# An LSTM, a quantized FFN, an RNN and a mixture of experts in one kernel: weight pieces turned a step later, loads waited for by pieces, biases ahead of the weights, four places for the halves of x2, empty expert units first

### What does this kernel compute?

```python
def lstm(x, h0, Wx, Wh, b):                 # layer 0, carried over t
    a = x[:, t] @ Wx + b + h @ Wh           # 4 gates of 256
    i, f, o = sigmoid(...); g = tanh(...)
    c = f * c + i * g;  h = o * tanh(c)

def ffn0(x):                                # 256 -> 768 -> 256
    # w: quantized to 4 bits in blocks of 32 columns; activations by their global maximum
    up, gate = qdq(x @ w_up.T), qdq(x @ w_gate.T)
    return qdq(qdq(gate * sigmoid(gate)) * up) @ w_down.T

def rnn(x, h0, Wx, Wh, b):                  # layer 1, carried over t
    h = tanh(h @ Wh + x[:, t] @ Wx + b)

def moe(flat):                              # 4096 tokens, 8 experts, top 2, one shared expert
    w = top2(softmax(flat @ router_w + router_b))
    return gelu(flat @ sw1 + sb1) @ sw2 + sb2 + sum_e w[:, e] * (gelu(flat @ rw1[e] + rb1[e]) @ rw2[e] + rb2[e])

x = x + ffn0(lstm(x, cond, ...))
x = x + moe(rnn(x, cond, ...))
```

### Which lines change?

Five things are changed. In turns of one weight piece the transpose moves from step 4 to step 5, the high half from 5 to 6 and the low half from 6 to 7. The load of the gate weights is issued ahead of the last chunk of x, and ScalarE and VectorE wait for the later chunks of x and for the up weights only ahead of turns 2 and 4. VectorE splits both biases ahead of the weights' low halves, and TensorE does the bias products and 14 transposes of the identity into a bank that is not read, and then waits for the weights. The first four halves of x2 have places of their own, where two pairs were used in turn; SyncE waits for the third and fourth transposes ahead of a load that overwrites their places. The table of units is turned by `lead`, the number of empty units, with four more steps: the empty units come first and the routed ones last.

```diff
@@ -62,7 +62,7 @@
 LATE = PIECES // 2 - 4
-PIECE_AT = {1: ((0, 2, 4, 4, 5, 6),), 2: ((0, 1, 2, 3, 3, 4), (4, 5, 6, 7, 7, 8))}
+PIECE_AT = {1: ((0, 2, 4, 5, 6, 7),), 2: ((0, 1, 2, 3, 3, 4), (4, 5, 6, 7, 7, 8))}
@@ -192,8 +192,9 @@
-        x2h = [tmp[:, 2048 + 512 * i:2304 + 512 * i].bitcast(F16) for i in range(2)]
-        x2l = [tmp[:, 2304 + 512 * i:2560 + 512 * i].bitcast(F16) for i in range(2)]
+        X2_AT = (2048, 2560, 3072, 3584)
+        x2h = [tmp[:, at:at + 256].bitcast(F16) for at in X2_AT]
+        x2l = [tmp[:, at + 256:at + 512].bitcast(F16) for at in X2_AT]
@@ -297,15 +298,19 @@
         CONSTS = 9
-        PREP_X = 17
+        PREP_B, PREP_X = 15, 19
         PREP0 = 21
...
         ROUTE_STEPS = 26
-        TABLE_STEPS = 16 + HALVES
+        lead, turned, real = spare[:, 1570:1571], spare[:, 1572:1572 + UNITS], spare[:, 1612:1612 + UNITS]
+        TABLE_STEPS = 4 + 16 + HALVES
         OUT0 = 16
...
          C_T1, C_T2, C_T3, C_T4, C_R) = range(20)
+
+        def x2_slot(n):
+            return n if n < 4 else n % 2
@@ -366,8 +371,8 @@
             turn_x(4)
+            sp.dma_start(wn[:, 0:IT, :], a["L0_ffn_w_gate"].rearrange("(q p) c -> p q c", p=P)).then_inc(d_ffn[0], 16)
             load_x(4)
-            sp.dma_start(wn[:, 0:IT, :], a["L0_ffn_w_gate"].rearrange("(q p) c -> p q c", p=P)).then_inc(d_ffn[0], 16)
             turn_x(5)
@@ -409,10 +414,13 @@
             for n in range(PAIRS):
+                if n == RNN_FROM:
+                    for early_ in (2, 3):
+                        sp.wait_ge(d_x2[early_], 32)
                 if n >= RNN_FROM - 1 and n - RNN_FROM + 1 < EARLY_PARTS:
...
                 sp.wait_ge(x2_lo, n + 1)
-                for dst, src in ((xh_t, x2h[n % 2]), (xl_t, x2l[n % 2])):
+                for dst, src in ((xh_t, x2h[x2_slot(n)]), (xl_t, x2l[x2_slot(n)])):
                     sp.dma_start_transpose(dst[:, 2 * n:2 * n + 2, :, :].rearrange("p j k c -> p (j k) c"),
@@ -618,9 +626,12 @@
-            pe.wait_ge(prep_v, PREP_X)
+            pe.wait_ge(prep_v, PREP_B)
             biases(1)
             biases(0)
+            for _ in range(14):
+                pe.transpose(ps[:, 7, 0:P], ident[:, :], ident[:, :])
+            pe.wait_ge(prep_v, PREP_X)
             pe.wait_ge(x_turned[0], 16)
@@ -1005,9 +1016,12 @@
             lstm_turn(0, ())
-            for c in range(3, len(X_CHUNKS) - 1):
-                act.wait_ge(d_x[c], 32)
-            with act.Fori(1, 1 + LATE) as i:
+            lstm_turn(1, (0,))
+            act.wait_ge(d_x[3], 32)
+            with act.Fori(2, 4) as i:
+                lstm_turn(i, (i - 1,))
+            act.wait_ge(d_x[4], 32)
+            with act.Fori(4, 1 + LATE) as i:
                 lstm_turn(i, (i - 1,))
@@ -1068,9 +1082,10 @@
                 act.wait_ge(x2_new, n + 1)
-                if n >= 2:
-                    act.wait_ge(d_x2[(n - 2) % 4], 32 * ((n - 2) // 4 + 1))
-                act.activation(x2h[n % 2], xn[:, 2 * n:2 * n + 2, :].rearrange("p t c -> p (t c)"), ACT.Copy).then_inc(x2_hi, 1)
+                if n >= 4:
+                    past = n - 4 if n < 6 else n - 2
+                    act.wait_ge(d_x2[past % 4], 32 * (past // 4 + 1))
+                act.activation(x2h[x2_slot(n)], xn[:, 2 * n:2 * n + 2, :].rearrange("p t c -> p (t c)"), ACT.Copy).then_inc(x2_hi, 1)
@@ -1255,15 +1270,16 @@
+            dve.wait_ge(d_b, 16 * 10)
+            dve.wait_ge(prep_v, 10)
+            bias(bhi0, brow0, braw0, nlow0)
+            assert n_prep == PREP_B
+            bias(bhi1, brow1, braw1, nlow1)
             for i, (hi, lo, raw, scale) in enumerate(w0_parts()):
...
                 if i == 1:
-                    dve.wait_ge(d_b, 16 * 10)
-                    dve.wait_ge(prep_v, 10)
-                    bias(bhi0, brow0, braw0, nlow0)
                     assert n_prep == PREP_X
-            bias(bhi1, brow1, braw1, nlow1)
             assert n_prep == PREP0
@@ -1329,8 +1345,10 @@
             dve.wait_ge(d_ffn[0], 16)
+            with dve.Fori(1, 4) as i:
+                lstm_turn(i, (i - 1,))
             dve.wait_ge(d_ffn[1], 16)
-            with dve.Fori(1, 1 + LATE) as i:
+            with dve.Fori(4, 1 + LATE) as i:
                 lstm_turn(i, (i - 1,))
@@ -1464,7 +1482,7 @@
                 dve.wait_ge(x2_hi, n + 1)
-                dve.tensor_tensor(x2l[n % 2], tiles, x2h[n % 2], ALU.subtract).then_inc(x2_lo, 1)
+                dve.tensor_tensor(x2l[x2_slot(n)], tiles, x2h[x2_slot(n)], ALU.subtract).then_inc(x2_lo, 1)
@@ -1635,7 +1653,10 @@
-                row(dve.tensor_tensor(reached, unit.unsqueeze(2).broadcast_to([P, UNITS, E]),
+                row(dve.tensor_scalar(lead, end[:, E - 1:E], -1.0, float(UNITS), ALU.mult, ALU.add))
+                row(dve.tensor_scalar(turned, unit, lead, float(UNITS), ALU.is_lt, ALU.mult))
+                row(dve.scalar_tensor_tensor(out=turned, in0=turned, scalar=lead, in1=unit, op0=ALU.subtract, op1=ALU.add))
+                row(dve.tensor_tensor(reached, turned.unsqueeze(2).broadcast_to([P, UNITS, E]),
                                       end.unsqueeze(1).broadcast_to([P, UNITS, E]), ALU.is_ge))
@@ -1644,10 +1665,11 @@
                 row(dve.tensor_copy(unit_i[:, 0, :], unit_f[:, 0, :]))
-                row(dve.scalar_tensor_tensor(out=unit_i[:, 2, :], in0=unit_f[:, 0, :], scalar=float(E), in1=unit_f[:, 1, :],
-                                             op0=ALU.is_lt, op1=ALU.mult))
-
-                row(dve.scalar_tensor_tensor(out=unit_f[:, 0, :], in0=unit_f[:, 0, :], scalar=REGION / UROWS, in1=unit,
+                row(dve.tensor_scalar(real, unit_f[:, 0, :], float(E), None, ALU.is_lt))
+                row(dve.scalar_tensor_tensor(out=unit_i[:, 2, :], in0=unit_f[:, 1, :], scalar=lead, in1=real,
+                                             op0=ALU.add, op1=ALU.mult))
+
+                row(dve.scalar_tensor_tensor(out=unit_f[:, 0, :], in0=unit_f[:, 0, :], scalar=REGION / UROWS, in1=turned,
                                              op0=ALU.mult, op1=ALU.add))
```

### What did one profiled run look like?

The page is one execution under the profiler, slowest core; times in us unless marked ns, Lnnn a source line. Parts: engine busy times, 40 slices in busy tenths (PEclk is TensorE's granted clock), DMA queues, the critical chain, the costliest instruction groups (busy, mean ns, idle before and its releaser), DMA issues.

```text
span 958.5 us, 28303 instructions
## 1 busy us (share of the span) xinstructions
PE 841.3 (88%) x10512; PEld 640.2 (67%) x10513; DVE 623.4 (65%) x1378; ACT 503.7 (53%) x985; POOL 214.8 (22%) x179
## 2 busy tenths in 40 slices
PE   4789988897799777789787998999898999999993
PEld 4778888887344233234376887777666888888883
DVE  5557666677744699979975755655753565656562
ACT  4546555564544699868764644666642232323230
POOL 1000000000000000000000000576474466556655
PEclk9999999999899999989988999999999999999997
DMA  6941010111000000000004456343547578777864
GB/s 173 162 85 23 16 22 16 23 26 34 1 0 1 0 1 0 0 1 0 0 6 94 112 127 165 114 149 104 181 119 183 78 102 108 99 96 107 100 90 50
DMA packets 122062, 66.31 MB, mean 69 GB/s; under 512 B 90865, under 2 KB 115844, under 8 KB 121990
## 3 DMA queue, kind: packets, MB, share of 16 engines
q1 hardware_dynamic: 106094, 42.01, 21.4%
q0 software_dynamic: 15856, 23.27, 13.3%
q10 hardware_dynamic: 40, 0.01, 0.0%
HBM read 19.20 MB, written 28.27 MB: 50 GB/s over the span
## 4 chain that ended last, share of the span: by engine, by line
PE 62%; DVE 19%; ACT 9%; issue 6%; DMA 2%; SPq 1%; DVEq 1%; POOL 0%; POOLq 0%; ACTq 0%
PE ps L661 12%; PE ps L890 11%; PE ps L907 11%; PE ps L587 6%; PE ps L687 6%; PE ps L781 4%; PE ps L767 3%; PE ps L703 3%; DVE maxes L1395 3%; PE ps L723 2%; ACT big L963 2%; ACT big L957 2%; DVE cstate L1276 2%; DVE big L1279 2%; DVE big L1415 2%
## 5 line engine op out<-in xcount | busy, mean ns | idle before, releaser
L534 POOL DMA_INDIRECT out<-tmp,wt_l x78 | 124.7, 1599 | 95.5 <-issue 55.5
L1175 ACT ACTIVATE tmp<-ps,b_t 128x256 f32<-128x256 f32 x156 | 65.5, 471 | 146.8 <-PE ps L890 146.8
L661 PE MATMUL ps<-xh,wt_h 128*128 (+1 forms) x288 | 111.7, 388 | 31.8 <-DVE maxes L1395 23.5
L488 POOL MEMSET wt_l<- 128x532 f16 x1 | 0.5, 541 | 583.3 <-PE ps L687 583.3
L587 PE MATMUL ps<-big 128*128 128x64 f16 x3072 | 102.7, 194 | 19.0 <-DVE big L1284 15.0
L587 PEld LDWEIGHTS ps<-big 128*128 128x128 f16 x3072 | 95.8, 98 | 28.3 <-DVE big L1284 23.9
L890 PE MATMUL ps<-big 128*128 128x256 f16 x936 | 110.4, 275 | 4.0 <-issue 3.2
L661 PE MATMUL ps<-xl,wt_h 128*128 (+1 forms) x288 | 111.4, 387 | 0.0
L661 PE MATMUL ps<-xh,wt_l 128*128 (+1 forms) x288 | 111.3, 386 | 0.0
L1395 DVE TENSOR_REDUCE maxes<-big x72 | 87.6, 1220 | 35.5 <-ACT big L1035 28.7
L907 PE MATMUL ps<-big 128*128 x936 | 108.4, 273 | 0.0
(11 more groups left out here) (236 smaller groups left out, 1598.3 us busy)
## 6 DMA issues: line engine op xcount, KB each, us to landing
tmp<-in_L_ffn_rw SPq DMA_DIRECT2D x16, 512.0 KB
out<-xn SPq DMA_DIRECT2D x16, 256.0 KB, 4.9
rows<-wt_l POOLq DMA_DIRECT2D x1, 1862.0 KB, 10.8
xn<-in_x SPq DMA_DIRECT2D x2, 768.0 KB, 9.3
out<-tmp,wt_l POOLq DMA_INDIRECT x78, 3.8
big<-in_L_cond_Wx SPq DMA_DIRECT2D x1, 1024.0 KB, 5.4
big<-in_L_cond_Wh SPq DMA_DIRECT2D x1, 1024.0 KB, 7.5
xn<-in_x SPq DMA_DIRECT2D x2, 512.0 KB, 6.6
```

Source lines behind the costliest of these rows:

```text
L534: pool.indirect_dma_start(out[:, :], bass.IndirectOffsetOnAxis(dst_i[:, at:at + 1], 0), yr[u][:, h * D:(h + 1) * D], None, bounds_check=T ...
L661: mm = pe.matmul(o, w[:, piece, k * P:(k + 1) * P], r[x][:, k, :, :], start=n == 0, stop=n == 5)
L1175: ins = act.activation(hfr[u % 2][:, ht * UROWS:(ht + 1) * UROWS], ps[:, 2 * (u % 2) + b, (ht % 2) * UROWS:(ht % 2 + 1) * UROWS], ACT.Gelu ...
```

### How long did it take before?

| | |
|---|---|
| median of 3 runs | 961.03 us (958.5 to 961.13) |
| profiled execution | 960.19 us, its span 958.5 us |
| mean granted TensorE clock | 0.969 |
| TensorE busy | 841.3 us, 88% |
| VectorE busy | 623.4 us, 65% |
| ScalarE busy | 503.7 us, 53% |
| GpSimd busy | 214.8 us, 22% |
| chain that ended last | TensorE 62%, VectorE 19%, ScalarE 9%, issue 6%, DMA 2% |

### What happened to the run time?

New time over old: 0.9898, so faster.

| | before | after |
|---|---|---|
| median of 4 runs | 960.6 us (958.5 to 961.13) | 949.7 us (947.67 to 951.41) |
| ratio, 95% interval | | 0.9898 [0.9874, 0.9922] |
| profiled execution, its span | 960.19 us, 958.5 us | 951.41 us, 949.7 us |
| mean granted TensorE clock | 0.969 | 0.966 |

A forecast was written before the change was run, and what follows sets the result against it. The kernel was taken as bound by chains of small waits, with whatever stands between two TensorE steps of the first recurrence paid in full. Sum: -6 - 5 - 2 - 3.3 + 2.5 = -13.8 us, about 947.5 us, range 942 to 955.

The forecast's parts named there:

- The turn of the pieces: First recurrence, turns 1 to 5: turning a weight piece a step later saves TensorE's pause of 1.71 us; about -6 us.
- The wait for the up weights: Before turn 1: VectorE's 4.10 us wait goes with waits by pieces, and a clock fall behind it; -5 us.
- strongest risk: Crowded queues return early savings as fetch stalls or late x pieces, tail scatters grow two waits: about 964 us; slower 0.02.
- The head: First 48 products, 4.70 us: early biases and 14 transposes bring the full rate, loads of x then stand close; -2 us.
- Four places for the halves of x2: Fourth half of x2: ScalarE's 3.56 us wait for transposes goes, and TensorE's down products hang on ScalarE; -3.3 us.
- Empty units first: Tail: single-unit experts come last, each waiting until the scatter before has landed, 4.91 us issue to issue; about +2.5 us.
- The four table steps: Making the table of units: the four further steps run under TensorE's work, with no term in the sum.

### Why the prediction held, and which of its terms did not

The main cause of the 10.9 us is the weight piece that is turned a step later. On TensorE the transposes stood between two steps of the recurrence and held the second of them, waiting 1.39 us for VectorE's product. With the later step that wait is gone in all of turns 1 to 5; with these steps alone put back the kernel took 957.05 us, 0.2% under before, where the whole change is 1.0% under. The forecast of 947.5 us with a range of 942 to 955 us held the 949.7 us, from six terms. By the traces these add up to -10.7 us, where -13.8 was forecast:

- **The turn of the pieces, forecast -6 us: measured -6.7 us.** Step 5, the one that the transposes held, fell from 4.79 to 3.12 us. The transposes in their new place cost 0.06 us, not the 0.3 estimated; the low half behind VectorE's fuller odd step cost 0.28, not 0.2. That is 1.33 us in each of five turns.
- **The wait for the up weights, forecast -5 us: measured -2.3 us.** This is the step that failed most. VectorE's wait of 4.10 us did go, but the forecast priced all of it, and took it for the only limit there. Behind a stop of its own TensorE was late as well: the tanh that VectorE needs next ended at 50.3 us, 1.6 us into the wait, and TensorE's next step stood only 2.48 us for VectorE, 2.31 more than usual. These 2.31 us and the half rate behind them (24 products in 2.72 us, else 1.50) are what went. Against them, TensorE stopped in the middle of a step, with no releaser in the profile, for 2.06 and 2.31 us, where it had stopped once for 3.91, and it waited 0.62 us for a turned piece of x. The granted clock fell to 0.50 (1.2 GHz) behind the second stop, where TensorE had stood for 2.31 us. With three loads moved some turns later, the four steps around these stops took 12.49 us instead of 18.75 and the kernel 944.86 us: the stops come with full DMA queues, and to wait for each load only where it is needed doesn't empty the queues. The forecast had named such stalls and late pieces of x as its strongest risk; they came in part.
- **The head, forecast -2 us: measured -1.55 us.** The forecast had the bias products moved ahead and 14 transposes bring the first 48 products out at the full rate. The rate came: 2.84 us for the products instead of 4.70 (2.84 to 3.50 in the four kernels with the transposes), and without the transposes 5.28 and a first cell 1.93 us later. Their start did not move (14.56 us, before 14.54): the transposes fill TensorE until then, and without them the products still waited 2.59 us for the turned x and began at 14.09. So the early biases alone gave no time, as the first cell without the transposes came at 21.20 us and before at 20.82; they made room for the transposes. The Trainium skill, "TensorE: Matmul & The Clock Gate", section "Part 1: The HAM clock gate", says that the engine's clock is throttled by default and that activity releases it; the rates agree, while the profile's granted clock reads 1.00 in both stretches and does not tell them apart.
- **Four places for the halves of x2, forecast -3.3 us: measured -3.24 us** between the first and the fifth sum; all five kernels with the four places took 10.8 us there, before 14.0. The waits for the transposes before the third and fourth half are gone. That the number met is partly luck: the forecast took it from the fourth half's 3.56 us alone, but 1.42 of these remain as the wait for VectorE's sum, so that the fourth half gave 2.1 us, and the third, with a wait of 2.53, gave the other 1.1.
- **Empty units first, forecast +2.5 us: measured +2.2 us at the tail.** One unit of one expert and then two of the next now stand last, and the last four scatters, those of the two, wait 3.68 us for a landing.
- **The four table steps, forecast as hidden: measured +0.9 us.** VectorE's chain, not TensorE, limits the stages in which the table is made: from 681.75 us to the fifth addition of the shared expert VectorE has no pause, and the fourth and fifth addition stand 12.65 us apart instead of 11.76. With the empty units last and these steps gone the distance is 11.75 us again, and the kernel took 945.47 us. So the rotation of the table costs some 3 to 4 us of what the other parts gain.

The waits by pieces and the places of x2 were not put back alone; their prices are read from the traces.

The rest of the ledger is not the change's, as far as the traces show. From the start of the down products to the first sum of x2 before took 15.39 us and after 16.89, but the four other kernels, with the same code there, took 16.84, 15.45, 16.20 and 16.52; the granted clock was 0.50 from 472.4 to 477.0 us in after and from 483 to 486 us in before. The start of the units gave back another 1.29 us. The first unit took 7.75 us from its first product to the first of its second half, with the clock at 0.50 for 4.6 us, while before and three other kernels took 6.93; and TensorE stood 3.61 us ahead of it, in the six traces between 2.61 and 3.90. The RNN's steps gained 0.75 us. What moves the clock's rise was not tried.

### What carries over to other kernels?

On an engine that works in order, look in each step for the instruction that waits for a product of the same step, and move it behind a step in which nothing waits for it; here one line of step numbers was worth 6.7 us. A wait that ends last is not yet the cost: before counting it, look for what else stands in its shadow, as TensorE's own stops did here, and count only what the next engine loses by it, here 2.31 of 4.10 us. Where results of one group must land before those of the next are issued, let the units that wait for nothing, here the empty ones, run out at the end.

### What did the runs show of the hardware beyond that?

TensorE's stop in the last step of turn 0 belongs to a place in its code, and needs full DMA queues. Six kernels are compared, of which one has three loads moved some turns later and the others have them early. Ahead of the stop lie 44 of the step's 48 products in before and 43 in the kernel without the 14 transposes, but 29 in the three with the transposes and the early loads: 14 or 15 products fewer for 14 instructions more, each with its own weight load. Where there is a second stop, it lies 126 products behind the first and moves with it, from the 11th product to the 25th without the transposes:

```profile
41.31 1.43 PE L595 MATMUL ps<-big 128*128 128x64 f16 x43 [0.18 <-DVE big L1298]
44.09 0.31 PE L595 MATMUL ps<-big 128*128 128x64 f16 x5 [1.35 <-issue]
...
50.84 1.54 PE L595 MATMUL ps<-big 128*128 128x64 f16 x25
52.60 1.41 PE L595 MATMUL ps<-big 128*128 128x64 f16 x23 [0.22 <-issue]
```

With their weight loads, 126 products are 252 instructions. With the early loads the first stop lasted 3.91, 2.06, 1.44, 3.70 and 1.35 us; with the loads later there was none. The larger of the trace's two instruction queues moved 0.85 MB in 52 packets, 16.3 KB each. The Trainium skill, "Runtime: NRT & Kernel Launch", section "Instruction fetch mechanics", says that an engine's instructions come in blocks of 16 KiB (256 instructions) by a DMA queue of the sequencer's own while the current block runs, at a cost that is mostly hidden. The packets' size and the distance of the stops agree, and the cost was hidden here only while the other queues were not full. That the stops are this fetch is argued from these agreements; the profile names no releaser for them.
